# Two experts of 64 rows in each routed slot of a mixture-of-experts stage

### Which function is being tuned?

```python
x = x + cross_attention(layernorm(x), ctx_2048, itok)   # 1024 rows of 256
x = x + attention(layernorm(x))
x = x + ffn(layernorm(x))

# ffn: E, TOPK, H, I, NSH = 8, 2, 256, 640, 2
logits = einsum('th,eh->te', xt, w_router)
topk_w, topk_i = top_k(sigmoid(logits), TOPK)
topk_w = topk_w / sum(topk_w)
comb = scatter of topk_w at topk_i                       # T x E
gate = silu(einsum('th,eih->tei', xt, wg))
up = einsum('th,eih->tei', xt, wu)
expert_out = einsum('tei,ehi->teh', gate * up, wd)
out = einsum('te,teh->th', comb, expert_out)
sgate = silu(einsum('th,jih->tji', xt, sg))
sup = einsum('th,jih->tji', xt, su)
out = out + einsum('tji,jhi->th', sgate * sup, sd)
```

### What does the change do?

A slot is now two halves of 64 rows, and each half has an expert of its own; 20 slots hold any choice of the router. A projection of a slot is done in two matmuls, one for rows 0 to 63 and one for rows 64 to 127, each writing 64 partitions of the PSUM bank. The first half's weights are read in SBUF as before; the second half's weights are loaded from DRAM for every slot, gate and up (1,280 KB) and down (640 KB) apart, each into one of two buffers. One pair of these buffers lies where shared expert 0 was, so expert 0 is done for all 8 tiles first, and two tiles of expert 1; then come the 20 slots, and then expert 1 of the other six tiles. The two shared experts no longer add up in PSUM: each adds to the rows in SBUF. The shared units read their rows where they lie, without the copy that went before each tile. The routed rows have two buffers in place of one.

```diff
-NU = (T * TOPK + E * (P - 1)) // P
+UR = P // 2
+NU = -(-((T * TOPK + E * (UR - 1)) // UR) // 2)
+STEPS = T // UR
+GU = KT * 2 * I
 ZC = 16
 
 
-NA = NT // 2
-UA = NA * NSH
+SHARED = [(j, i) for j in range(NSH) for i in range(NT)]
+NF = NT + 2
+NL = len(SHARED) - NF
...
         upto = sb("upto", [P, E, E])
-        xn3 = sb("xn3", [P, NT, D])
+        steps_of = sb("steps_of", [P, STEPS])
+        unit_no = sb("unit_no", [P, 2 * NU])
+
+        x_up = sb("x_up", [P, GU])
+        xn3 = x_up[:, 0:NT * D].rearrange("p (n d) -> p n d", d=D)
         xT_all = sb("xT_all", [P, NT, KT, P])
+        b_down = sb("b_down", [P, IC * D])
+        b_up = [w_shared[:, 0, 0:GU], x_up[:]]
+        b_dn = [w_shared[:, 0, GU:], b_down[:]]
...
-        xs = sb("xs", [P, D])
+        xs = sb("xs", [P, 2, D])
...
-        got = [xn3[:], xT_all[:].rearrange("p n k t -> p n (k t)")]
+        got = [xn3, w_shared[:, 0, 0:NT * D].rearrange("p (n d) -> p n d", d=D)]
...
-            def load_slots(u):
-                after(sp, uxT_ps, u)
-                sp.dma_start(xs[:], x_slots[u]).then_inc(xs_in, 16)
+            def load_slots(u, parity):
+                after(sp, uxT_ps, u - 1)
+                sp.dma_start(xs[:, parity], x_slots[u]).then_inc(xs_in[parity], 16)
+
+            def second_expert(u):
+                e = sp.value_load(owner_i[0:1, 2 * u + 1:2 * u + 2], min_val=0, max_val=E - 1)
+                return dram["w_routed"][bass.ds(e, 1)].rearrange("e p n -> p (e n)")
+
+            def load_up(u, parity):
+                sp.dma_start(b_up[parity], second_expert(u)[:, 0:GU]).then_inc(b_up_in[parity], 16)
+
+            def load_dn(u, parity):
+                sp.dma_start(b_dn[parity], second_expert(u)[:, GU:]).then_inc(b_dn_in[parity], 16)
 
             def store_slots(u):
-                sp.wait_ge(y_done, NA + u + 1)
+                sp.wait_ge(y_done, NF + u + 1)
                 sp.dma_start(y_slots[u], y_sb[:]).then_inc(y_out, 16)
+
+            def around(u, parity, x, up):
+
+                if x:
+                    load_slots(u + 2, parity)
+                if up:
+                    sp.wait_ge(gb_ps, NF + u + 2)
+                    load_up(u + 3, 1 - parity)
+                if x:
+                    sp.wait_ge(y_ps, NF + u + 1)
+                    load_dn(u + 2, parity)
+                store_slots(u)
 
             x_slots = dram["x_slots"].rearrange("(u p) d -> u p d", p=P)
             y_slots = dram["y_slots"].rearrange("(u p) d -> u p d", p=P)
+            sp.wait_ge(slots_done, 1)
+            load_dn(1, 1)
             sp.wait_ge(scattered, 16 * TOPK * NT)
-            load_slots(0)
-            load_slots(1)
-            with sp.Fori(0, NU - 2) as u:
-                load_slots(u + 2)
-                store_slots(u)
-            store_slots(NU - 2)
-            store_slots(NU - 1)
+            load_slots(0, 0)
+            load_slots(1, 1)
+            load_up(1, 1)
+            sp.wait_ge(gb_ps, NT)
+            load_up(0, 0)
+            sp.wait_ge(y_ps, NT)
+            load_dn(0, 0)
+            sp.wait_ge(gb_ps, NF + 1)
+            load_up(2, 0)
+            for u in range(NU):
+                around(u, u % 2, u < NU - 2, u < NU - 3)
...
+            unit(0)
+            unit_T(0)
+            slot_ends()
+            unit(1)
+            shared_out(0, 0)
+            unit_T(1)
+            slots()
+            unit(2)
+            shared_out(1, 1)
+            for n in range(2, NF):
+                unit_T(n)
+                unit(n + 1)
+                shared_out(n, SHARED[n][1])
+            with dve.Fori(0, NU) as u:
+                unit_T(NF + u)
+                unit(NF + u + 1)
+                routed_out(u)
+            ready = {NL - 3: range(0, 3), NL - 2: range(3, NT - 2)}
+            for t in range(NL - 1):
+                n = NF + NU + t
+                unit_T(n)
+                unit(n + 1)
+                shared_out(n, SHARED[NF + t][1])
+                for i in ready.get(t, ()):
+                    combine(i).then_inc(out_ready, 1)
+            n = NF + NU + NL - 1
             unit_T(n)
-            unit(n + 1)
-            combine(NT - 2)
-            unit_T(n + 1)
-            shared_out(NT - 1, NU)
-            dve.wait_ge(y_done, NT + NU)
-            combine(NT - 1)
+            combine(NT - 2).then_inc(out_ready, 1)
+            link(combine(NT - 1))
+            dve.wait_ge(y_ps, n + 1)
+            added(NT - 1).then_inc(out_ready, 1)
...
-            def shared_x(i, routed):
-                after(act, gb_ps, 2 * i + routed)
-                alone()
-                act.copy(xnT[:], xT_all[:, i]).then_inc(uxT, 1)
-
             def routed_x(u):
-                act.wait_ge(gb_ps, UA + u)
+                act.wait_ge(gb_ps, NF + u)
                 act.wait_ge(uxT_ps, u + 1)
-                act.copy(xnT[:], ps[:, 7, 0:D].rearrange("p (k t) -> p k t", t=P)).then_inc(uxT, 1)
+                act.copy(xnT[:], ps[:, 7, 0:D].rearrange("p (k t) -> p k t", k=KT)).then_inc(uxT, 1)
 
...
-            def down(n, w, first, final):
+            def shared_down(n, at):
+                j = SHARED[at][0]
                 pe.wait_ge(hT_a, n + 1)
                 pe.wait_ge(hT_b, n + 1)
+                after(pe, y_done, n)
                 for c in range(IC):
-                    last = pe.matmul(ps[:, 6, 0:D], hidT[:, c, :], w(KT * 2 * I + c * D, D),
-                                     start=first and c == 0, stop=final and c == IC - 1)
-                if final:
-                    last.then_inc(y_ps, 1)
-
-            def shared(j):
-                return lambda at, n: w_shared[:, j, at:at + n]
-
-            def routed(e):
-                return lambda at, n: w_routed[:, e, at:at + n]
-
-            def expert(u):
-                return pe.value_load(owner_i[0:1, bass.ds(u, 1)], min_val=0, max_val=E - 1)
-
-            def slots_T(u):
-                pe.wait_ge(xs_in, (u + 1) * 16)
+                    last = pe.matmul(ps[:, 6, 0:D], hidT[:, c, :], w_shared[:, j, GU + c * D:GU + (c + 1) * D],
+                                     start=c == 0, stop=c == IC - 1)
+                last.then_inc(y_ps, 1)
+
...
+            def first_expert(u):
+                return pe.value_load(owner_i[0:1, bass.ds(2 * u, 1)], min_val=0, max_val=E - 1)
+
+            def pair_up(e, parity, signal, lo, hi, banks):
+
+                for bk, c in zip(banks, (0, I)):
+                    for k in range(KT):
+                        at = k * 2 * I + c + lo
+                        for w, rows in ((w_routed[:, e, at:at + hi - lo], slice(0, UR)),
+                                        (b_up[parity][:, at:at + hi - lo], slice(UR, P))):
+                            last = pe.matmul(ps[rows, bk, 0:hi - lo], xnT[:, k, rows], w, start=k == 0, stop=k == KT - 1)
+                last.then_inc(signal, 1)
+
+            def pair_a(n, e, parity):
+                pe.wait_ge(hid_a, n)
+                pair_up(e, parity, ga_ps, 0, CA, (0, 2))
+
+            def pair_b(n, e, parity):
+                pe.wait_ge(hid_b, n)
+                pair_up(e, parity, gb_ps, CA, I, (1, 3))
+
+            def pair_down(n, e, parity):
+                pe.wait_ge(hT_a, n + 1)
+                pe.wait_ge(hT_b, n + 1)
+                pe.wait_ge(y_done, n)
+                for c in range(IC):
+                    for w, rows in ((w_routed[:, e, GU + c * D:GU + (c + 1) * D], slice(0, UR)),
+                                    (b_dn[parity][:, c * D:(c + 1) * D], slice(UR, P))):
+                        last = pe.matmul(ps[rows, 6, 0:D], hidT[:, c, rows], w, start=c == 0, stop=c == IC - 1)
+                last.then_inc(y_ps, 1)
+
+            def slots_T(u, parity, nth):
+                pe.wait_ge(xs_in[parity], nth)
...
+            for n in range(1, NF):
+                shared_a(n, n)
+                hidden_T(n - 1)
+                shared_b(n, n)
+                if n == NF - 1:
+                    slots_T(0, 0, 16)
+                shared_down(n - 1, n - 1)
             pe.wait_ge(slots_done, 1)
             pe.wait_ge(wr_in, 16 * (E // 4))
             pe.wait_ge(late_in, 16 * (E - E // 4))
-            pe.wait_ge(uxT, NA + 1)
-            e = expert(0)
-            unit_a(n + 2, routed(e))
-            hidden_T(n + 1)
-            unit_b(n + 2, routed(e))
-            slots_T(1)
-            down(n + 1, shared(1), False, True)
-
-            def routed_unit(u, load):
-                now, ahead = expert(u), expert(u + 1)
-                pe.wait_ge(uxT, NA + 2 + u)
-                unit_a(UA + 1 + u, routed(ahead))
-                hidden_T(UA + u)
-                unit_b(UA + 1 + u, routed(ahead))
+            pe.wait_ge(uxT, 1)
+            pe.wait_ge(b_up_in[0], 16)
+            e = first_expert(0)
+            pair_a(NF, e, 0)
+            hidden_T(NF - 1)
+            pair_b(NF, e, 0)
+            slots_T(1, 1, 16)
+            shared_down(NF - 1, NF - 1)
...
```

(231 more changed lines are left out.)

### What does the profiler show before the change?

One profiled execution on the slowest core, in us unless ns is written; L12 is line 12 of the kernel. 1 busy time (PEld: TensorE's weight loads), 2 busy tenths in 40 slices (PEclk: granted clock), 3 DMA queues, 4 the chain that ended last, 5 costly groups with the idle time before them and its releaser, 6 DMA issues. The chain is left out here.

```text
span 579.1 us, 11121 instructions
## 1 busy us (share of the span) xinstructions
PE 542.0 (94%) x4017; PEld 433.9 (75%) x4018; DVE 270.2 (47%) x577; ACT 168.1 (29%) x326; POOL 56.1 (10%) x63
## 2 busy tenths in 40 slices
PE   9497999999999768999699999999999999999997
PEld 7466878878888757887477777777777777777775
DVE  2644677677667536898644222222222222222234
ACT  0133444445445304444322122222222222221111
POOL 1100000000000002212202700000000000005310
PEclk9688999999999989999989999999999999999999
DMA  9600000000099049000060200111111111102211
GB/s 290 228 19 20 1 20 18 0 18 18 13 369 389 1 156 393 3 1 0 11 263 29 100 29 18 36 36 36 36 36 36 36 36 36 36 19 72 63 45 46
DMA packets 22332, 43.65 MB, mean 75 GB/s; under 512 B 3841, under 2 KB 19009, under 8 KB 21026
## 3 DMA queue, kind: packets, MB, share of 16 engines
q1 hardware_dynamic: 18578, 37.67, 17.9%
q0 software_dynamic: 1536, 4.20, 2.3%
q10 hardware_dynamic: 2192, 1.42, 0.9%
HBM read 34.10 MB, written 9.18 MB: 75 GB/s over the span
## 5 line engine op out<-in xcount | busy, mean ns | idle before, releaser
L1538 PE MATMUL ps<-w_routed,xnT 128*128 x368 | 106.6, 433 | 0.0
L1538 PEld LDWEIGHTS ps<-w_routed,xnT 128*128 128x128 f32 x368 | 68.1, 190 | 23.0
L1538 PE MATMUL ps<-w_shared,xnT 128*128 128x384 f32 (+1 forms) x256 | 75.8, 440 | 0.0
L1102 ACT COPY hidT<-ps 128x384 f32<-128x384 f32 x39 | 18.7, 479 | 185.4 <-PE ps L1157 185.4
L827 DVE COPY hidT<-ps 128x256 f32<-128x256 f32 x39 | 16.5, 424 | 109.2 <-PE ps L1157 109.2
L1538 PEld LDWEIGHTS ps<-w_shared,xnT 128*128 128x128 f32 x256 | 48.1, 193 | 17.1 <-issue 1.5
L1157 PE MATMUL ps<-ident,w_routed 128*128 128x128 f32 x400 | 51.5, 275 | 9.3 <-ACT w_routed L954 2.9
L1157 PEld LDWEIGHTS ps<-ident,w_routed 128*128 128x128 f32 x400 | 44.2, 140 | 16.6 <-DVE w_routed L552 4.8
L1562 PE MATMUL ps<-w_routed,hidT 128*128 x230 | 53.4, 379 | 0.0
L1562 PEld LDWEIGHTS ps<-w_routed,hidT 128*128 128x128 f32 x230 | 42.1, 190 | 4.8
L1562 PE MATMUL ps<-w_shared,hidT 128*128 128x256 f32 x160 | 37.2, 380 | 0.6 <-ACT hidT L1102 0.6
(11 more groups left out here) (161 smaller groups left out, 723.5 us busy)
## 6 DMA issues: line engine op xcount, KB each, us to landing
w_routed<-in_w_routed SPq DMA_DIRECT2D x8, 1920.0 KB, 13.5
w_shared<-in_w_shared SPq DMA_DIRECT2D x1, 3840.0 KB, 12.6
x_slots<-sil SPq DMA_DIRECT2D x16, 184.0 KB, 2.5
xs<-x_slots SPq DMA_DIRECT2D x23, 128.0 KB, 2.0
y_slots<-y_sb SPq DMA_DIRECT2D x23, 128.0 KB, 1.7
w_routed<-in_ctxT SPq DMA_DIRECT2D x16, 128.0 KB, 2.2
w_shared<-in_w_o SPq DMA_DIRECT2D x1, 2048.0 KB, 14.1
x_sb<-in_x ACTq DMA_DIRECT2D x1, 1024.0 KB, 10.3
```

Source lines behind the costliest of these rows:

```text
L1102: act.copy(hidT[:, 0:3, :], ps[:, 4, 0:CA].rearrange("p (c t) -> p c t", t=P)).then_inc(hT_a, 1)
L1538: last = pe.matmul(ps[:, b, 0:hi - lo], xnT[:, k, :], w(k * 2 * I + c + lo, hi - lo), start=k == 0, stop=k == KT - 1)
```

### How long did it take before?

| | |
|---|---|
| median of 3 executions | 582.17 us (581.02 to 585.48) |
| the profiled execution, its time | 580.96 us |
| the profiled execution, its span | 579.1 us |
| TensorE matmul, busy | 542.0 us (94%) |
| TensorE weight load, busy | 433.9 us (75%) |
| VectorE, busy | 270.2 us (47%) |
| ScalarE, busy | 168.1 us (29%) |
| TensorE in 351 to 500 us, of 149 us | 149.00 us busy, granted clock 1.00 |
| moved by DMA | 43.65 MB |
| routed units, shared units | 23, 16 |

### What was expected?

TensorE was taken to bound the routed stage. From 582.2 us, minus 21.7 (fewer units), plus 10 (halves), plus 3 (rows), minus 1 (edges) gave 572.5, lowered to 570 us for hidden trailing; range 559 to 584.

### What happened to the run time?

Slower: a run takes 2.6% more time than it did.

The kernel became slower: 597.93 us median (596.24 to 606.27) against 582.45 us (580.49 to 587.27) for the kernel before, a ratio of 1.0255 with a 95% interval of 1.022 to 1.029.

The account below looks back on a forecast made before the run.

Parts of the forecast that it names:

- the allowance of 0.15 us a unit: Routed units: TensorE waits for slots' rows, 2.0 us when alone, queued behind the weights; 3 us added in all.
- about 6 us of transfers against a unit of 7.2 us: Routed units: loading 1,920 KB of weights a unit fits within the unit's time.
- The strongest way to be slower: Routed units: long halves don't overlap, 690 us; or queueing of 1.5 us a unit alone, near 597 us; slower: chance 0.12.
- The other way: Routed projections: halves don't overlap, doubling roughly 6.5 of 7.24 us a unit; adds 130 us, 690 us; slower: chance 0.12.
- The halves' price: Routed projections: second half trails the first by about one instruction before full-width transposes; 0.5 us a unit, 10 us added.
- The 2.5 us that the prediction took off: Routed units: some trailing of second halves may hide behind the next weight loads, so 570 us instead of 572.5.
- The 1 us saved at the edges: Shared units and end: expert 0 first drops some copies and the final combine is shorter; 1 us saved.
- The three units saved: Routed loop: 23 units become 20 at an unchanged 7.24 us each, removing 21.7 us.
- the prediction's sum of 572.5 us: Whole kernel: 582.2 - 21.7 + 10 + 3 - 1 = 572.5 us, before settling on 570.

### Why was the prediction wrong?

The forecast was 570 us (559 to 584) and faster; the kernel took 597.93 us, against 582.45 us before.

**The main cause** is the load of a slot's rows. It is asked for only after the previous slot's down projection, with the down weights and the store issued first, and lands behind the 1,920 KB that each slot now loads for its second half: 4.2 us (median) in place of 2.0 us. TensorE must transpose those rows ahead of the next down projection, so the request, the landing and the projection form a loop of 9.05 us a unit on average, where TensorE's own work takes 7.95 us. With the rows asked for one unit earlier, and nothing else changed, the 20 slots took 158.95 us in place of 181.06, and the kernel 578.12 us. That is 22.1 us for the slots, more than the whole loss of 15.5 us against the kernel before. With the late request kept, but the weights cut to 16 columns, the slots took 158.87 us: it takes both, the late request and the weights ahead of it. Of the 22.1 us, 13.5 us are idle time of TensorE in front of the rows' transposes. The rest went with these waits: down projections after them took longer, some at half clock (3.89 us to the next gate instruction after the first long wait, 2.57 us in the same place with the rows early), and the jump of the loop showed with about 0.6 in place of 0.3 us.

**The step that failed** is the allowance of 0.15 us a unit, 3 us in all, for TensorE waiting for rows; with what followed from the waits it measured 22.1 / 20 = 1.1 us a unit. The prediction set about 6 us of transfers against a unit of 7.2 us and found that they fit. They do: with the early request all of the weights moved in units of 7.95 us, at 283 GB/s in the middle of the slots. But capacity says nothing about when a small load behind them lands, and the prediction did not follow the order of the issues round to the next projection. The Trainium skill, "DMA: Bandwidth & Descriptors", Queues, rings and completion order, says that each DMA engine takes the descriptors of a ring in their order; the trace agrees, 2.1 us for the rows with the weights cut to 16 columns, 4.2 us behind all of them.

**The strongest way to be slower** that the prediction named, rows queueing for 1.5 us a unit and about 597 us in all, has the mechanism that the runs showed. That its number came within 1 us of the 597.93 us is partly luck: the rows cost 1.1 us a unit and not 1.5, and dearer halves and a longer end made up the rest. The other way, halves that don't overlap, did not: two halves start within 0.01 us and go on at the pace of one full-width instruction.

**The halves' price** was set at 0.5 us a unit, 10 us, for a second half that trails the first. It measured 0.77 us a unit in the kernel before with nothing but the halves added, so 15 us for 20 units. The second half doesn't trail; in the trace the time lies at four changes between full and half width in each unit (0.59 us together) and at the jump of the loop, which shows now (0.34 us every second unit with the rows early). That the engine empties at each change was not tested. The 2.5 us that the prediction took off because some of the trailing might hide were not found either.

**The 1 us saved at the edges** was not there: the shared units took 1.4 us more in all, and the end, from the last transposes on, 2.5 us more. There six combine instructions of VectorE, which add the gathered outputs of the slots to the rows, came to stand ahead of its last copy of hidden values, and TensorE waited 3.10 us for that copy; before the change it waited 0.61 us in this place, for ScalarE. With the combine spread over earlier units, in one execution, the end shrank from 9.74 to 7.2 us.

**The three units saved**, 21.7 us, were right. Without the rows' wait the routed stretch would be 21.7 - 15 = about 6 us shorter than before, and 158.95 against 166.17 us were measured: 7.2 us shorter. So the change had a gain in it, but a small one even without the loop: the kernel with the rows asked for early is 0.7% (0.25% to 1.1%) faster than the kernel before. The three misses, about 19 us for the rows, 5 for the halves and 5 at the edges, make up the distance from the prediction's sum of 572.5 us to the 599.33 us of the traced execution within about 2 us.

### What carries over to other kernels?

When a stream of large loads is added to a queue, list every small load on that queue with the moment at which it is asked for, and follow it round to the instruction that lets the next request go: if request, landing behind the large loads and the work after it add up to more than a unit, that loop sets the unit, even though the bandwidth fits. A second buffer is of use only if the request really goes out a unit earlier; here the rows had their second buffer, and one moved line of issue was worth 19.8 us. Count the changes between full-width and half-width matmuls as well: here the two halves ran side by side at the pace of one full-width instruction, and each unit paid about 0.15 us at each of its four changes.

### What did the runs show of the hardware?

Of the changed kernel's four waits for rows of over 2 us (2.11, 2.20, 2.19 and 2.33 us), TensorE's clock fell to half around or after three. After the wait of 2.33 us it came back at full clock and fell a little later:

```profile
534.62 0.38 PE L1610 MATMUL ps<-w_routed,hidT 128*64 x1
...
534.84 0.54 PE L1610 MATMUL ps<-w_routed,hidT 128*64 x1
...
535.59 0.63 PE L1610 MATMUL ps<-w_routed,hidT 128*64 x1
...
536.02 0.63 PE L1610 MATMUL ps<-w_routed,hidT 128*64 x1
```

Starts of one half's matmuls of 256 columns go from 0.22 us apart to 0.43 us apart: from 2.4 to 1.2 GHz. The granted clock of a stretch with a wait of 1.06 us, and of the stretch above (columns as for the stretch of 400 to 450 us):

```profile
420.00:430.00 10.00, 8.46 (x64) 4.55 (x63) 1.82 (x4) 1.63 (x4) 0.00 (x0) 1.00 0.78 267
...
530.00:540.00 10.00, 7.67 (x48) 3.95 (x46) 1.40 (x3) 1.01 (x3) 0.00 (x0) 0.83 0.24 63
```

So three of the long waits cost more than their own length. After the fourth, of 2.19 us, the granted clock stayed at 1.00 (515 to 525 us), so the length of the wait alone doesn't decide it here; what else does is not shown. With the rows early, the granted clock was 1.00 from 351 to 521 us.
